# Attention over heads: the maximum batch by batch, scores in 32-row tiles, values as 32-column tiles

## The chip, the core and the metric

The kernel runs on one core of a Trainium2 chip. A core has five engines with queues of their own: TensorE (PE, its weight loads shown as PEld), VectorE (DVE), ScalarE (ACT), GpSimd (POOL) and SyncE (SP), which here issues the DMAs. PE writes into PSUM, eight banks of 128 rows by 512 float32; POOL works on SBUF alone in this kernel. The metric is the time on the device in microseconds, the median of the runs.

## The reference, cut to what matters

Eight batches of 128 rows by 512 columns pass through eight layers. The change is in the first, an attention whose softmax runs over axis 0, which here holds batch and head together: at each pair of a query and a key, 8 batches times 16 heads = 128 numbers share one maximum and one sum.

```python
    Q = proj(q, Wq, bq)          # [b * 16, s, 32]; K and V from ctx_4096 likewise
    scores = jnp.einsum('bqd,bkd->bqk', Q, K) / jnp.sqrt(jnp.asarray(hd, jnp.float32))
    attn = jax.nn.softmax(scores, axis=0)
    res = jnp.einsum('bqk,bkd->bqd', attn, V)
    out = res.reshape(b, head_num, s, hd).transpose(0, 2, 3, 1).reshape(b, s, hd * head_num)
...
x = x + _L0_xattn_ref(_layernorm(x, axis=-1), ctx_4096, ctx_4096, ...)
x = x + _L0_ffn_ref(_layernorm(x, axis=-1), ...)      # ranked_lora: the next stage
```

## The kernel before, in words

The order of every engine is written out by hand; semaphores tie the engines together, and each stage is a block at whose end all engines meet before the next one starts. `cross_attention_over_heads` is the first block.

The projections are done in a high and a low part of float32r: twelve matmuls of 128x512 a unit (`split_product`, L44 to L46). There are 8 units for the keys (kT), 8 for the values (v) and 8 for the queries (qT), 24 in all, in that order; between the key units PE turns the normalised rows of x (L140). ACT adds the bias of kT and qT (L355), DVE that of v (L432). POOL makes the low parts of the value weights and then the row scales (`row_rstd`, L127, L128), and DVE normalises with them (L134).

The scores of a batch are 16 heads of [128 keys, 128 queries]. A head has 32 channels, a quarter of the 128 rows of kT. Before, DVE and POOL copy the heads of qT apart into a tile with zeros in the other rows (`part_heads`, L199), and four matmuls of 128x512 multiply it by all of kT (L317). ACT copies the scores to SBUF (L389); DVE takes the maximum over the heads (L441) and over the batches so far (L444). After the last batch the maximum of all is known: DVE and POOL subtract it (`shift`, L209), ACT takes the exponential (L398), PE sums through the identity into one bank (L324, with two pairs of batches added by POOL and DVE at L216), DVE adds the bank's four columns of heads and inverts (L451, L452), and DVE and POOL multiply every batch by the inverse (`divide`, L203). The values are 16 matmuls a batch with the probabilities as weights and 128 columns of v, of which 32 are used (L347); DVE adds the result to x with a strided view (L462) and takes the row statistics of the next layer (L121, L122), from which POOL makes the row scales (L127, L128).

## Time and profile before

| | us |
|---|---|
| median of 3 runs (1384.79 to 1386.72) | 1385.4 |
| the profiled execution's own time | 1387.82 |
| its span in the profile | 1385.8 |
| first DMA of the next stage issued at | 204.68 |

The span is cut by time, not by engine: the attention over heads is what happens before 204.68 us, some 15% of the span. Engine names and lines in a row are those of the kernel; "[2.03 <-PE ps L46]" is idle time of the engine before the row and what ended it.

### The profile page before, as it was taken

The page shows a single profiled execution, that of the slowest core. Times are in us where ns is not written, and L with a number is a line of the kernel's source. Part 1 is how long each engine was busy: PE and PEld are TensorE (multiplying, and loading weights), DVE is VectorE, ACT ScalarE, POOL GpSimd, SP SyncE. Part 2 cuts the span into 40 slices and gives each one's busy share as a digit, 9 for nine tenths or more (in the row PEclk, how much of TensorE's full clock was granted, in tenths as well). Part 3 has the DMA queues.
Part 4 walks back from the last instruction along what each step waited for, and adds up shares of the span by engine and source line. Part 5 has one row for each costly group of instructions (what it writes and reads, how often), then busy time and mean ns, then how long its engine had stood idle before and what let it go on. Part 6 is the DMA issues. An engine that isn't in the chain of part 4 may idle for free. (4 is left out here: it accounts for less than half of the span.)

```text
span 1385.8 us, 17000 instructions
## 1 busy us (share of the span) xinstructions
PE 1242.8 (90%) x5620; PEld 879.2 (63%) x5620; DVE 919.8 (66%) x1560; ACT 423.5 (31%) x1103; POOL 492.7 (36%) x440
## 2 busy tenths in 40 slices
PE   5995789889999999999999999858999799797876
PEld 4852386467777777777777777636788455344433
DVE  5249785487776777777676777644654679766775
ACT  4132302113232323233233232335332144312443
POOL 3212454354434343444434343112120114452442
PEclk9997798989999999999999999989999989997998
DMA  5000004011010101011010100024000300000001
GB/s 222 0 0 0 1 9 167 15 53 31 23 39 24 38 23 38 23 38 30 26 35 25 36 24 7 0 84 162 0 0 1 117 1 2 0 1 0 1 1 61
DMA packets 21494, 47.10 MB, mean 34 GB/s; under 512 B 4225, under 2 KB 5250, under 8 KB 19906
## 3 DMA queue, kind: packets, MB, share of 16 engines
q1 hardware_dynamic: 21442, 46.43, 9.9%
q8 instruction: 30, 0.49, 0.1%
q14 instruction: 22, 0.18, 0.0%
HBM read 44.33 MB, written 2.10 MB: 33 GB/s over the span
## 5 line engine op out<-in xcount | busy, mean ns | idle before, releaser
L785 POOL TENSOR_TENSOR a_qT<-a_turned 128x512 f32<-128x512 f32 x64 | 81.5, 1274 | 271.2 <-DVE a_turned L1004 271.2
L943 ACT ACTIVATE a_prob<-ps,a_bias 128x128 f32<-128x128 f32 x256 | 90.6, 366 | 175.2 <-DVE a_bias L1033 175.2
L44 PE MATMUL ps<-a_wo,a_oT 128*128 (+1 forms) x256 | 112.6, 440 | 10.7 <-DVE a_oT L56 10.7
L1026 DVE COPY_PREDICATED ps<-a_hidden,a_fill 128x512 f32<-128x512 int32 x64 | 71.7, 1120 | 66.3 <-issue 65.7
L44 PE MATMUL ps<-a_xT,a_wq 128*128 128x512 f32 x256 | 112.0, 437 | 0.2 <-DVE a_xT L56 0.2
L46 PE MATMUL ps<-a_wo,a_oT 128*128 (+1 forms) x256 | 102.1, 399 | 0.0
L45 PE MATMUL ps<-a_xT,a_wq 128*128 128x512 f32 x256 | 101.6, 397 | 0.0
L46 PE MATMUL ps<-a_xT,a_wq 128*128 128x512 f32 x256 | 101.5, 396 | 0.0
L45 PE MATMUL ps<-a_wo,a_oT 128*128 (+1 forms) x256 | 101.0, 395 | 0.0
L885 PEld LDWEIGHTS ps<-a_kT,a_qT 128*128 128x128 f32 x512 | 66.6, 193 | 41.7 <-issue 38.9
L127 POOL TENSOR_SCALAR varpe<-meanvar 128x1 f32<-128x1 f32 x64 | 28.8, 450 | 161.0 <-DVE meanvar L122 161.0
L885 PE MATMUL ps<-a_kT,a_qT 128*128 128x128 f32 x512 | 69.9, 280 | 6.3 <-POOL a_qT L785 5.7
L1012 DVE TENSOR_TENSOR x<-x,ps 128x512 f32<-128x512 f32 x64 | 44.0, 688 | 44.8 <-PE ps L46 44.6
L856 PEld LDWEIGHTS ps<-a_wv,ctxT 128*128 128x128 f32 x512 | 66.9, 191 | 5.8
L955 ACT CAST a_oT<-ps 128x512 fp32r<-128x512 f32 x64 | 37.5, 587 | 107.6 <-PE ps L903 107.6
L952 ACT COPY a_probT<-ps 128x512 f32<-128x512 f32 x64 | 37.6, 587 | 98.1 <-PE ps L140 98.1
L856 PE MATMUL ps<-a_wv,ctxT 128*128 (+1 forms) x512 | 67.3, 274 | 0.0
L140 PE MATMUL ps<-ident,xn 128*128 128x128 f32 x192 | 37.0, 333 | 32.8 <-DVE xn L134 31.2
L903 PE MATMUL ps<-a_probT,a_v 128*128 128x512 f32 x128 | 65.4, 592 | 0.7 <-ACT a_probT L952 0.7
L1002 DVE TENSOR_TENSOR a_turned<-ps,a_cos 128x512 f32<-128x512 f32 x80 | 54.7, 684 | 16.4 <-PE ps L846 14.9
L44 PEld LDWEIGHTS ps<-a_wo,a_oT 128*128 128x128 f32 x256 | 48.9, 191 | 19.0 <-DVE a_oT L56 12.3
L134 DVE TENSOR_SCALAR xn<-x,meanvar,rstd 128x512 f32<-128x512 f32 x64 | 42.8, 678 | 26.7 <-PE ps L140 10.7
(312 smaller groups left out, 3031.5 us busy)
## 6 DMA issues: line engine op xcount, KB each, us to landing
a_piece<-in_a_wq SPq DMA_DIRECT2D x32, 256.0 KB, 2.6
a_piece<-in_a_wo SPq DMA_DIRECT2D x32, 256.0 KB, 3.0
f_whole<-in_f_w SPq DMA_DIRECT2D x6, 1024.0 KB, 5.5
ctxT<-in_ctxT SPq DMA_DIRECT2D x2, 1024.0 KB, 7.7
x<-in_x SPq DMA_DIRECT2D x8, 256.0 KB, 11.4
f_w<-in_f_w SPq DMA_DIRECT2D x2, 1024.0 KB, 7.6
a_wk<-in_a_wk SPq DMA_DIRECT2D x8, 256.0 KB, 2.5
a_wv<-in_a_wv SPq DMA_DIRECT2D x1, 2048.0 KB, 13.4
```

The source lines that it names most:

```text
L44: nc.tensor.matmul(out, weights[HI], moving[HI], start=first, stop=False)
L45: nc.tensor.matmul(out, weights[HI], moving[LO], start=False, stop=False)
L46: return nc.tensor.matmul(out, weights[LO], moving[HI], start=False, stop=last)
L134: return self.nc.vector.tensor_scalar(out, self.x[:, b, :] if row is None else row, self.meanvar[:, b, 0:1], self.rstd[:, b:b + 1], ALU.su ...
L785: nc.gpsimd.tensor_tensor(dst, turned[:, slot, 0, :], turned[:, slot, 1, :], ALU.add)\
L856: last = nc.tensor.matmul(ps[:, V_BANK, 0:HD], k.ctxT[:, c, b * P:(b + 1) * P], wv[:, g, c, :], start=c == 0, stop=c == C - 1)
L885: last = nc.tensor.matmul(ps[:, S_BANK, h * P:(h + 1) * P], qT[:, h, b * P:(b + 1) * P], kT[:, b * P:(b + 1) * P], start=True, stop=True)
L903: nc.tensor.matmul(ps[:, OT_BANK, :], v[:, b, :], probT[:, b % 2, :], start=True, stop=True)\
L943: nc.scalar.activation(prob[:, slot, h, :], ps[:, S_BANK, h * P:(h + 1) * P], ACT.Exp, bias=bias[:, slot, h:h + 1], scale=scale, accum_out ...
L1002: nc.vector.tensor_tensor(turned[:, slot, 0, :], bank, cos[:, tok], ALU.mult)
L1012: nc.vector.tensor_tensor(k.x[:, b, :], k.x[:, b, :], ps[:, Y_BANK + b % 2, :], ALU.add)\
L1026: nc.vector.copy_predicated(scores, hidden[:, b, :].unsqueeze(1).to_broadcast([P, R, P]), fill[:, :].unsqueeze(1).to_broadcast([P, R, P])) ...
```

## The change

The maximum is now a running one. `heads_max(b)` reduces each half of the batch's scores in the banks, and joins the halves and the running maximum of the batches before. `shift(b)` subtracts the maximum so far, reading the banks and writing SBUF, and ACT takes the exponential at once. The sum over all batches is kept as a running total, rescaled by exp(old maximum - new maximum) at each batch: POOL forms the head sums of batches 0 to 5 and the total, PE those of batches 6 and 7. At the end a factor exp(maximum of b - last maximum) / total corrects each batch (`divide`).

The scores are 16 matmuls with 32 rows of kT and qT each, in two halves of eight, and go to banks 0 to 3; the copies of the heads (L199), the memset and the copy of the scores to SBUF (L389) are gone. The values are 16 matmuls with 32 columns of v as weights, so that the output comes out turned; ACT copies it (`copy_o`), PE turns it back, and DVE adds it. The last four query units stand between the scores of batches 0 to 3, value units 0 to 3 between those of batches 4 to 7, 4 and 5 behind the two head sums of PE, 6 and 7 behind the values of batches 0 and 1. The exponentials of batches 2 and 3 lie in the tile of the transposed context, which is loaded again from o_ready 4 on; grouped attention, two stages later, waits for it. The rows of x are loaded between the halves of the context, and POOL makes the first row scales before any low part, and the low parts in quarters.

```diff
-            for b in range(NB):
-                if b >= 2:
-                    pe.wait_ge(S["scores_copied"], b - 1)
-                pe.wait_ge(S["apart_pool"], b + 1)
-                pe.wait_ge(S["apart_dve"], (R - 1) * (b + 1))
...
-            for b in (*PE_ROWS, *DVE_PAIR):
-                shift(nc.vector, S["shifted"], b)
-            sum_pair(dve, nc.vector, S["apart_dve"], 1, DVE_PAIR)
...
+    WK, WQ, WV = 0, 1, 2
+    SUM_ON_PE = (NB - 2, NB - 1)
+    S_BANK, KQ_BANK, XV_BANK, O_BANK, Y_BANK = 0, 4, 6, 0, 2
...
+        late = k.sb(ctx, "a0_E", [P, NB - 2, R, C, P])
...
+            for b in range(4):
+                k.load(sp, f"x{b // 2}", k.x[:, b, :], x_dram[b])
+            k.load(sp, "ctxT1", k.ctxT[:, :, HALF:TOK], ctxT_dram[1])
...
+            k.load(sp, "a0_w2", whole[:, 0, :, :], w["Wv"])
+            sp.wait_ge(S["o_ready"], 4)
+            for half in range(2):
+                k.load(sp, "ctxT_again", k.ctxT[:, :, half * HALF:(half + 1) * HALF], ctxT_dram[half])
...
+            def difference(b):
+                pool.wait_ge(S["max_ready"], b + 1)
+                after_first(pool, S["step_exp"], b - 1)
+                nc.gpsimd.tensor_tensor(step[:, :], runmax[:, b - 1, :], runmax[:, b, :], ALU.subtract)\
+                  .then_inc(S["step_ready"], 1)
+            def head_sum(b):
+                e = [exps(b, half).rearrange("p r c q -> p (r c q)") for half in range(2)]
+                pool.wait_ge(S["exp_ready"], 2 * b + 2)
+                link(nc.gpsimd.tensor_tensor(pairs[:, :], e[0], e[1], ALU.add))
+                link(nc.gpsimd.tensor_tensor(pairs[:, 0:D], pairs[:, 0:D], pairs[:, D:2 * D], ALU.add))
+                link(nc.gpsimd.tensor_tensor(pairs[:, 0:D // 2], pairs[:, 0:D // 2], pairs[:, D // 2:D], ALU.add))
+                out = part[:, 2, :] if b else total[:, :]
+                link(nc.gpsimd.tensor_tensor(out, pairs[:, 0:P], pairs[:, P:2 * P], ALU.add))
+            def running_total(b, more):
+                pool.wait_ge(S["step_exp"], b)
+                link(nc.gpsimd.tensor_tensor(total[:, :], total[:, :], step[:, :], ALU.mult))
+                nc.gpsimd.tensor_tensor(total[:, :], total[:, :], more, ALU.add).then_inc(S["total_ready"], 1)
...
+            for c in range(C):
+                w_low(nc.gpsimd, S["wv_low"], wkv_parts, 0, c)
+            for b in range(NB - 2):
+                if b:
+                    difference(b)
+                head_sum(b)
+                if b:
+                    running_total(b, part[:, 2, :])
+            for b in SUM_ON_PE[:1]:
+                difference(b)
+                pool.wait_ge(S["part_ready"], 1)
+                running_total(b, part[:, 0, :])
+            difference(NB - 1)
+            nc.gpsimd.tensor_tensor(factor[:, :, :], runmax[:, :, :],
+                                    runmax[:, NB - 1, :].unsqueeze(1).to_broadcast([P, NB, P]), ALU.subtract)\
+              .then_inc(S["spread_ready"], 1)
+            pool.wait_ge(S["part_ready"], 2)
+            running_total(NB - 1, part[:, 1, :])
...
+            def scores(b, half):
+                if half == 0:
+                    pe.wait_ge(S["kq_copied"], 12 if b < 4 else 16)
+                after_first(pe, S["shifted"], 2 * b - 1 + half)
+                tok = slice(b * P, (b + 1) * P)
+                for c in range(C):
+                    for r in (2 * half, 2 * half + 1):
+                        rows = slice(HD * r, HD * (r + 1))
+                        last = nc.tensor.matmul(ps[:, S_BANK + r, c * P:(c + 1) * P], kT[rows, c, tok], qT[rows, c, tok],
+                                                start=True, stop=True)
+                last.then_inc(S["s_ready"], 1)
+            def add_heads(b):
+                pe.wait_ge(S["kq_copied"], 16)
+                for half in range(2):
+                    pe.wait_ge(S["exp_ready"], 2 * b + half + 1)
+                    e = exps(b, half)
+                    for r in range(2):
+                        last = nc.tensor.matmul(ps[:, KQ_BANK + b % 2, :], k.ident[:, :],
+                                                e[:, r, :, :].rearrange("p c q -> p (c q)"),
+                                                start=half == 0 and r == 0, stop=half == 1 and r == 1)
+                last.then_inc(S["sum_ready"], 1)
+            def attend(b):
+                pe.wait_ge(S["v_copied"], b + 1)
+                after_first(pe, S["o_copied"], b - 1)
+                for half in range(2):
+                    pe.wait_ge(S["probs"], 2 * b + half + 1)
+                    e = exps(b, half)
+                    for c in range(C):
+                        for r in range(2):
+                            rows = slice(HD * (2 * half + r), HD * (2 * half + r + 1))
+                            head = R * c + 2 * half + r
+                            last = nc.tensor.matmul(ps[rows, O_BANK + b % 2, c * P:(c + 1) * P],
+                                                    v[:, b, head * HD:(head + 1) * HD], e[:, r, c, :],
+                                                    start=True, stop=True)
+                last.then_inc(S["o_ready"], 1)
...
+            pe.wait_ge(S["wq_low"], C)
+            pe.wait_ge(S["xt_low"], 4)
+            for u in range(8, 12):
+                project(u, wq_parts, x_parts[0], u % C)
+                if u == 8:
+                    turn_rows(NB - 1)
+            for b in range(NB):
+                scores(b, 0)
+                scores(b, 1)
+                if b == 0:
+                    pe.wait_ge(S["xt_low"], NB)
+                if b < 4:
+                    project(12 + b, wq_parts, x_parts[1], b)
                 else:
+                    values(b - 4)
+            add_heads(SUM_ON_PE[0])
+            values(4)
+            add_heads(SUM_ON_PE[1])
+            values(5)
+            pe.wait_ge(S["shifted"], 2 * NB)
+            for b in range(NB + 1):
+                if b < NB:
+                    attend(b)
+                    if b < 2:
+                        values(6 + b)
+                if b >= 1:
+                    turn_back(b - 1)
...
+            for b in range(NB):
+                if b < 4:
+                    copy_kq(12 + b, qT, 0, b, 1)
+                for half in range(2):
+                    act.wait_ge(S["shifted"], 2 * b + half + 1)
+                    e = exps(b, half)
+                    nc.scalar.activation(e, e, ACT.Exp, scale=scale).then_inc(S["exp_ready"], 1)
+                if b:
+                    act.wait_ge(S["step_ready"], b)
+                    nc.scalar.activation(step[:, :], step[:, :], ACT.Exp, scale=scale).then_inc(S["step_exp"], 1)
+            act.wait_ge(S["spread_ready"], 1)
+            nc.scalar.activation(factor[:, :, :], factor[:, :, :], ACT.Exp, scale=scale).then_inc(S["factor_ready"], 1)
+            for b in range(NB):
+                copy_o(b)
...
+            def heads_max(b):
+                for half in range(2):
+                    dve.wait_ge(S["s_ready"], 2 * b + half + 1)
+                    s = ps[:, S_BANK + 2 * half:S_BANK + 2 * half + 2, :].rearrange("p r (c q) -> p q (r c)", c=C)
+                    nc.vector.tensor_reduce(half_max[:, half, :], s, AX.X, ALU.max).then_inc(S["half_max"], 1)
+                dve.wait_ge(S["half_max"], 2 * b + 2)
+                if b:
+                    link(tt(half_max[:, 0, :], half_max[:, 0, :], half_max[:, 1, :], ALU.max))
+                    tt(runmax[:, b, :], half_max[:, 0, :], runmax[:, b - 1, :], ALU.max).then_inc(S["max_ready"], 1)
+                else:
+                    tt(runmax[:, b, :], half_max[:, 0, :], half_max[:, 1, :], ALU.max).then_inc(S["max_ready"], 1)
+            def shift(b):
+                top = runmax[:, b, :].unsqueeze(1).to_broadcast([P, 2 * C, P])
+                for half in range(2):
+                    s = ps[:, S_BANK + 2 * half:S_BANK + 2 * half + 2, :].rearrange("p r (c q) -> p (r c) q", c=C)
+                    tt(exps(b, half).rearrange("p r c q -> p (r c) q"), s, top, ALU.subtract)\
+                      .then_inc(S["shifted"], 1)
...
+            def divide(b):
+                link(tt(factor[:, b, :], factor[:, b, :], inv[:, :], ALU.mult))
+                f = factor[:, b, :].unsqueeze(1).to_broadcast([P, 2 * C, P])
+                for half in range(2):
+                    e = exps(b, half).rearrange("p r c q -> p (r c) q")
+                    tt(e, e, f, ALU.mult).then_inc(S["probs"], 1)
...
+            for b in range(NB):
+                heads_max(b)
+                shift(b)
+                if 5 <= b:
+                    add_bias(b - 5)
+            add_bias(3)
+            pe_sum(0)
+            add_bias(4)
+            pe_sum(1)
+            dve.wait_ge(S["total_ready"], NB - 1)
+            link(nc.vector.reciprocal(inv[:, :], total[:, :]))
+            dve.wait_ge(S["factor_ready"], 1)
+            for b in range(NB + 2):
+                if b < NB:
+                    divide(b)
+                if b < 3:
+                    add_bias(5 + b)
+                if b >= 2:
+                    add(b - 2)
```

The rows of each engine's program show the move. First DVE around one batch. Before, its copies of heads and its reduction (L441) read SBUF, and all shifts come behind the last maximum:

```order
L199 COPY a_apart<-a_qT 32x4x128 x3
L441 TENSOR_REDUCE a_rowmax<-a_E 128x128
L444 TENSOR_TENSOR a_allmax<-a_allmax,a_rowmax 128x128
L441 TENSOR_REDUCE a_rowmax<-ps 128x128
L444 TENSOR_TENSOR a_allmax<-a_allmax,a_rowmax 128x128
L209 TENSOR_TENSOR a_E<-a_E,a_allmax 128x2048 x5
```

Of the change, the same engine from the second batch on (half_max holds the two halves' maxima, runmax the running ones):

```order
L466 TENSOR_REDUCE a_half_max<-ps 128x128 x2
L469 TENSOR_TENSOR a_half_max<-a_half_max 128x128
L470 TENSOR_TENSOR a_runmax<-a_half_max,a_runmax 128x128
L480 TENSOR_TENSOR a_E<-ps,a_runmax 128x1024 x2
L466 TENSOR_REDUCE a_half_max<-ps 128x128 x2
```

The shift has moved into the batch. Beside it POOL, which before stood between two large shifts, now runs seven operations a batch:

```order
L231 TENSOR_TENSOR a_step<-a_runmax 128x128
L238 TENSOR_TENSOR a_pairs<-a_E 128x1024
L239 TENSOR_TENSOR a_pairs<-a_pairs 128x512
L240 TENSOR_TENSOR a_pairs<-a_pairs 128x256
L242 TENSOR_TENSOR a_part<-a_pairs 128x128
L247 TENSOR_TENSOR a_total<-a_total,a_step 128x128
L248 TENSOR_TENSOR a_total<-a_total,a_part 128x128
```

All seven read and write SBUF. At the end of the stage DVE before has a division (L203) of 2048 columns a batch in most batches, and the addition to x:

```order
L203 TENSOR_TENSOR a_E<-a_E,a_inv 128x2048
L462 TENSOR_TENSOR x<-x,ps 128x16x32
L121 BN_STATS stats<-x 128x6
L122 BN_AGGR meanvar<-stats 128x2
L203 TENSOR_TENSOR a_E<-a_E,a_inv 128x2048
```

and of the change, in every batch:

```order
L122 BN_AGGR meanvar<-stats 128x2
L496 TENSOR_TENSOR a_factor<-a_factor,a_inv 128x128
L500 TENSOR_TENSOR a_E<-a_E,a_factor 128x1024 x2
L506 TENSOR_TENSOR x<-x,ps 128x16x32
L121 BN_STATS stats<-x 128x6
```

One instruction of the division has become three, and POOL divides no batch any more.

## Rows read from the trace of the kernel before

**Rows 1.** Stretches of the stage: each engine's busy time, granted clock, DMA share, GB/s.

```profile
12.70:86.60 73.90, 71.70 (x320) 58.59 (x320) 26.40 (x47) 19.23 (x27) 22.00 (x21) 1.00 0.13 48
86.60:130.20 43.60, 30.59 (x64) 12.25 (x64) 38.49 (x34) 13.08 (x7) 3.90 (x6) 0.92 0.00 1
130.20:166.40 36.20, 27.20 (x48) 11.09 (x48) 26.75 (x10) 14.84 (x8) 17.69 (x3) 0.77 0.00 0
166.40:203.40 37.00, 32.22 (x256) 31.51 (x256) 34.71 (x30) 0.00 (x0) 26.50 (x16) 0.91 0.01 1
```

**Rows 2.** Timeline, 15 to 22.5 us: start, duration, engine, line, operation.

```profile
15.91 4.60 POOL L56 TENSOR_TENSOR a_w<-a_whole,a_w 128x2048 fp32r<-128x2048 f32 x1 [14.84 <-ACT a_w L362]
...
21.98 0.66 PE L140 MATMUL ps<-ident,xn 128*128 128x128 f32 x4 [1.40 <-DVE xn L134]
```

**Rows 3.** Timeline, ACT, then PE, at the end of the query projections.

```profile
85.91 0.69 ACT L355 ACTIVATE a_qT<-ps,a_bqk 128x512 f32<-128x512 f32 x1 [2.03 <-PE ps L46]
...
86.65 3.70 PE L317 MATMUL ps<-a_apart,a_kT 128*128 128x512 f32 x8 [0.78 <-ACT a_qT L355]
```

**Rows 4.** Groups by form, DVE: busy us, mean ns of one, idle before.

```profile
L441 DVE TENSOR_REDUCE a_rowmax<-ps 128x128 f32<-128x2048 f32 x1 | 2.3, 2291 | 0.0
...
L444 DVE TENSOR_TENSOR a_allmax<-a_allmax,a_rowmax 128x128 f32<-128x128 f32 x7 | 2.0, 292 | 0.2
...
L452 DVE RECIPROCAL a_inv<-a_total 128x128 f32<-128x128 f32 x1 | 1.0, 953 | 0.0
```

**Rows 5.** Timeline, 1287 to 1293 us, token attention, a later stage with tiles.

```profile
1287.82 1.14 PE L1965 MATMUL ps<-a_spread_k,a_q 64*128 64x256 f32 x8
...
1288.19 2.06 POOL L1911 TENSOR_TENSOR a_prob<-a_prob,a_inv 128x1024 f32<-128x1024 f32 x1 [1.58 <-DVE a_inv L2082]
...
1289.00 1.23 DVE L2072 TENSOR_REDUCE a_top<-ps 128x32 f32<-128x1024 f32 x1 [0.52 <-PE ps L1965]
...
1290.26 1.23 DVE L2074 TENSOR_TENSOR a_prob<-ps,a_top 128x1024 f32<-128x1024 f32 x1
...
1290.70 1.06 PE L1986 MATMUL ps<-a_probT,a_spread_v 128*32 128x512 f32 x8 [0.73 <-ACT a_probT L2054]
...
1291.52 1.06 ACT L2042 ACTIVATE a_prob<-a_prob 128x1024 f32<-128x1024 f32 x1 [0.87 <-DVE a_prob L2074]
```

**Rows 6.** Timeline, PE: 128x512 and 128x128 matmuls with all 128 rows.

```profile
157.58 7.03 PE L324 MATMUL ps<-a_apart,ident 128*128 128x512 f32 x16
...
186.89 14.53 PE L347 MATMUL ps<-a_v,a_E 128*128 128x128 f32 x128 [0.26 <-DVE x L462]
```

**Rows 7.** Source line 209: duration ns minimum/median/maximum, first and last start.

```profile
L209 DVE TENSOR_TENSOR a_E<-a_E,a_allmax x5: 2278/2293/6621, 130.2 to 147.7; 128x2048 f32<-128x2048 f32 x5
L209 POOL TENSOR_TENSOR a_E<-a_E,a_allmax x2: 6581/6597/6613, 130.2 to 136.8; 128x2048 f32<-128x2048 f32 x2
```

**Rows 8.** Groups by form, POOL: busy us, mean ns of one, idle before.

```profile
L785 POOL TENSOR_TENSOR a_qT<-a_turned 128x512 f32<-128x512 f32 x64 | 81.5, 1274 | 271.2 <-DVE a_turned L1004 271.2
...
L1897 POOL TENSOR_TENSOR a_spread_v<-a_values,a_of_key 128x128 f32<-128x128 f32 x8 | 3.2, 401 | 0.0
L56 POOL TENSOR_TENSOR a_rope_parts<-a_rope,a_rope_parts 128x1024 fp32r<-128x1024 f32 x1 | 2.3, 2347 | 1.2 <-ACT a_rope_parts L602 1.2
```

**Rows 9.** Timeline, DVE, POOL and SP, last part of the stage.

```profile
185.71 1.03 DVE L462 TENSOR_TENSOR x<-x,ps 128x512 f32<-128x512 f32 x1
...
187.61 1.03 DVE L462 TENSOR_TENSOR x<-x,ps 128x512 f32<-128x512 f32 x1
...
187.78 0.22 POOL L127 TENSOR_SCALAR varpe<-meanvar 128x1 f32<-128x1 f32 x1 [1.26 <-DVE meanvar L122]
...
188.08 0.57 POOL L128 TENSOR_TENSOR rstd<-varpe,mhalf 128x1 f32<-128x1 f32 x1
...
203.24 0.18 DVE L122 BATCH_NORM_AGGREGATE meanvar<-stats 128x2 f32<-128x6 f32 x1
...
204.68 0.33 SPq L112 DMA_DIRECT2D f_ag<-in_f_ag  x1
```

More of the change, by code:

```diff
@@ L161, in cross_attention_over_heads @@
         kT = k.sb(ctx, "a0_kT", [P, C, TOK])
[L162 to L164 removed]
+        half_max = k.sb(ctx, "a0_half_max", [P, 2, P])
+        runmax = k.sb(ctx, "a0_runmax", [P, NB, P])
+        factor = k.sb(ctx, "a0_factor", [P, NB, P])
+        step = k.sb(ctx, "a0_step", [P, P])
+        pairs = k.sb(ctx, "a0_pairs", [P, 2 * D])
+        part = k.sb(ctx, "a0_part", [P, 3, P])
@@ L182, in cross_attention_over_heads @@
-        WK, WV, WQ = 0, 1, 2
-        PE_ROWS, POOL_PAIR, DVE_PAIR = (0, 1, 2, 3), (5, 6), (4, 7)
-        EXP_ORDER = (0, 1, 5, 2, 3, 6, 4, 7)
-        assert DVE_PAIR[1] == NB - 1
-        POOL_ROWS = (2, 5)
+            x_parts = [k.sb(early, f"a0_xT{half}", [P, 2, C, HALF], F32R) for half in range(2)]
+            wq_parts = k.sb(early, "a0_wq", [P, 2, C, D], F32R)
+        late = k.sb(ctx, "a0_E", [P, NB - 2, R, C, P])
+        over_ctx = k.ctxT[:, :, :].rearrange("p (b a) (e c q) -> p b a e c q", b=2, e=2, c=C)
@@ new lines, in cross_attention_over_heads @@
+        over_ctx = [[over_ctx[:, n, half, :, :, :] for half in range(2)] for n in range(2)]
+        v = whole[:, :, :, :].rearrange("p s c n -> p (s c) n")
+        S = {n: k.sem("a0_" + n) for n in (
+            "kq_ready", "kq_copied", "v_ready", "v_copied", "w_high", "wk_low", "wq_low", "wv_low", "ctx_high",
+            "ctx_low", "xt_low", "s_ready", "half_max", "max_ready", "shifted", "exp_ready", "step_ready", "step_exp",
+            "sum_ready", "part_ready", "total_ready", "spread_ready", "factor_ready", "probs", "o_ready", "o_copied",
+            "y_ready", "added")}
@@ L212, in sum_pair, with exps @@
-        def sum_pair(eng, engine, sem, slot, pair):
-            eng.wait_ge(S["exp_ready"], max(EXP_ORDER.index(b) for b in pair) + 1)
-            e0, e1 = (E[:, b, :, :, :].rearrange("p c r q -> p (c r q)") for b in pair)
-            engine.tensor_tensor(apart[:, slot, :, :, :].rearrange("p c r q -> p (c r q)"), e0, e1, ALU.add)\
-              .then_inc(sem, 1)
-        def w_low(eng, engine, sem, i):
-            eng.wait_ge(S["w_high"], i + 1)
-            low_part(engine, w_parts[:, LO, i % 2, :, :], whole[:, i % 2, :, :], w_parts[:, HI, i % 2, :, :])\
-              .then_inc(sem, 1)
+        def exps(b, half):
+            if b in (2, 3):
+                return over_ctx[b - 2][half]
+            return late[:, b if b < 2 else b - 2, 2 * half:2 * half + 2, :, :]
@@ L321, in _ @@
-            pe.wait_ge(S["scores_copied"], NB - 1)
-            def add_heads(heads, first=False, last=False):
-                for c in range(C):
-                    done = nc.tensor.matmul(ps[:, 0, :], k.ident[:, :], heads[:, c, :, :].rearrange("p r q -> p (r q)"),
-                                            start=first and c == 0, stop=last and c == C - 1)
-                return done
-            for b in PE_ROWS:
-                pe.wait_ge(S["exp_ready"], EXP_ORDER.index(b) + 1)
-                add_heads(E[:, b, :, :, :], first=b == 0)
@@ L331, in _ @@
-            pe.wait_ge(S["apart_pool"], NB + 1)
-            add_heads(apart[:, 0, :, :, :])
-            pe.wait_ge(S["apart_dve"], (R - 1) * NB + 1)
-            add_heads(apart[:, 1, :, :, :], last=True).then_inc(S["sum_ready"], 1)
-            for b in range(NB):
-                if b in POOL_ROWS:
-                    pe.wait_ge(S["probs_pool"], POOL_ROWS.index(b) + 1)
-                else:
-                    pe.wait_ge(S["probs_dve"], b + 1 - sum(row < b for row in POOL_ROWS))
-                if b >= 2:
-                    pe.wait_ge(S["added"], b - 1)
-                for c in range(C):
-                    for r in range(R):
-                        h = R * c + r
-                        last = nc.tensor.matmul(ps[:, 4 * (b % 2) + c, r * P:(r + 1) * P], E[:, b, c, r, :],
-                                                v[:, b * D + h * HD:b * D + h * HD + P], start=True, stop=True)
-                last.then_inc(S["out_ready"], 1)
+                after_first(pe, S["xt_low"], b - 1)
```

253 lines of the change are left out of this document (95 added, 158 removed).

## Prediction, before the change was run

> **What bounds the kernel now.** I first cut the stage into stretches [rows 1]. Up to 86.6 us PE is the bound (71.7 of 73.9 us busy). Then comes a tail of 117 us with no single bound: from 86.6 to 130.2 DVE is busy 38.5 of 43.6 us and PE 30.6; from 130.2 to 166.4 the three steps shift, exponential and sum stand one behind the other, PE is busy 27.2 of 36.2 us, at a mean granted clock of 0.77; from 166.4 to 203.4 DVE is busy 34.7 of 37. So DVE sets the tail and the wait for the last maximum adds to it. At the stage's start PE stands 1.4 us because POOL is in a low part of 4.6 us when the first row scale is due [rows 2]. Everything is judged by the end of the last row statistics at 203.42, since the next stage's first DMA follows it by 1.26 us [rows 9], in both kernels.
>
> **Start.** With POOL free, PE's first turn follows the second key unit at about 20.45 instead of 21.98: -1.5 us. ctxT1 now arrives behind four rows of x (1 MB, under 3 us), but its low part is first needed by the fifth key unit, near 27 us. The value units leave their place before the queries (they come back below). From 20.45 the same six key units and seven turns run as before, the eighth turn moves behind the first query unit, so four query units start near 40.1. A unit takes 2.72 us (ACT's wait 2.03 plus 0.69 per unit [rows 3]); four and a turn of 0.5 give 51.5. ACT's copy delays the first scores by some 0.9 us, as at 86.65 [rows 3]: they start at 52.4.
>
> **One batch, without collisions.** The shapes stand in token attention, a later stage [rows 5]. There four matmuls of 256 columns in two row tiles take 1.14 us; with full rows the pace is 0.88 us for 512 columns (7.03 us for eight [rows 6]), so these four would take 1.7 us in a row: neighbouring row tiles run together. Half a batch of scores, eight matmuls of 128 columns in two tiles, is the same number of columns, and DVE's reduction starts 1.18 us after them. Reduction and shift of 128x1024 take 1.23 each, the exponential 1.06 [rows 5], a maximum of 128x128 0.29 [rows 4]; 0.03 us lies between linked operations. Let s be the end of a batch's first shift. Second shift to s+1.25; scores of the next first half done s+1.23; reductions to 2.48 and 3.73; two maxima to 4.38; first shift to s+5.63. PE in that time has 1.8 us of scores and 2.72 of projection and is not the bound, so the 8 moved units (4 of queries, 4 of values), 21.8 us of PE time, are hidden. So T = 5.63 without collisions.
>
> **The collision that the change adds.** The two maxima read two SBUF tensors each, and stand on that loop. POOL now runs seven SBUF operations in a batch: 2.35 (128x1024), 1.27 (512), about 0.6 (256, between its neighbours) and four of 0.40 [rows 8], 5.8 us and 0.09 between each, 6.4 in all. What happens when both engines use two SBUF inputs is in [rows 7]: one DVE operation takes 2.28 us alone and up to 6.62 beside POOL, POOL's take 6.60. POOL's own time for that shape is 4.60 [rows 2] or a little less, so both figures are about 2.28 + 4.35: they take turns, whole instruction by whole instruction. DVE operations with at most one SBUF tensor keep 1.23 us beside POOL (1289.00 in [rows 5], inside POOL's 1288.19 to 1290.25), so only the maxima and the divisions suffer.
> The Trainium skill, SBUF — State Buffer, section "SBUF: two separate sides", says the same in a rule: the port pair of VectorE and GpSimd is "an exclusive lock, not a bandwidth split", and a VectorE operation with two SBUF inputs needs it. By that rule T is the one below; if the two shared bandwidth, maxima of 0.29 would hardly stretch and T would stay 5.63. The trace agrees with the lock: 6.62 = 2.28 + 4.35 in [rows 7].
> Turn by turn: the second exponential of a batch ends at s+1.30+1.06 = 2.36, POOL's 128x1024 runs 2.45 to 4.8. The first maximum is due at 3.76 and waits till 4.8, ends 5.1. POOL's 512 is queued by then and runs to 6.37; the second maximum waits, ends 6.66; first shift ends at s+7.92. POOL is done with the rest by s+9.2, before its next 128x1024 at s+10.3, so this repeats. T = 7.9: +2.3 a batch. Bounds: 5.63 (no turn lost) to 7.9 (both lost); I take 7.9, since the alternation in [rows 7] is complete.
> Sum: batch 0 has one maximum and no POOL: s0 = 52.4+1.2+1.25+1.25+0.3+1.2 = 57.6. Its exponentials wait for ACT's copy of query unit 12, POOL starts at 60.15, s1 = 65.6. Five of 7.9 give s6 = 105.1. In the last step POOL waits for PE's sum, so 5.63 plus a bias addition of 0.7 in DVE's order: s7 = 111.4.
>
> **From there to the inverse.** PE: value unit 3 to 110.1, sum of batch 6 (four matmuls of 0.86, 3.45) to 113.55, value unit 4 to 116.3, sum of batch 7 to 119.75. DVE reduces that bank to 120.8 (0.69), POOL rescales and adds (2 x 0.40 and two gaps) to 121.8, DVE inverts (0.95 [rows 4]) to 122.9. POOL's factor (2.35) and its exponential are done at 119.8, hidden behind PE. Against 166.4 before this is -43.5 us; it holds value units 0 to 4, 13.6 us of PE time.
>
> **The divisions.** A batch costs DVE 0.29 + 0.03 + 2 x 1.23 = 2.80 for the division, which was 2.28 in six batches and on POOL in two. The addition to x with its statistics is 1.90 (185.71 to 187.61 [rows 9]); its view of x stays strided (I keep 1.03; 0.69 would be the other end, -2.7 over eight). POOL's two row scale operations (0.22 and 0.57 [rows 9]) fall between the three operations of the next division: 0.2 before the first half, 0.57 before the second, +0.75 in five batches. DVE: divisions 0 and 1 and bias 5 to 129.2; bias 6 waits for value unit 6, 130.4; division 2 to 133.2; bias 7 waits for unit 7, 135.05 (PE has values of batch 1 and unit 7 one behind the other); addition 0 to 136.95. Then five of 2.80+0.75+1.90 = 5.45 to 164.2 and two additions to 168.0. PE's tiles (two halves of about 1 us and a turn), ACT's copy of 0.6 and the turn back fit inside 5.45. The last y is there at about 165, before its addition is due. Column tiles run together too: four matmuls of 512 columns take 1.06 us where 3.5 would be due one by one [rows 5, 6]. The reload of ctxT, 2 MB, starts behind batch 3's values near 142; 48 GB/s at a share of 0.13 [rows 1] means some 370 GB/s at full share, so 6 us, long over at 168.
> Total: 168.0 - 203.4 = -35.5 us. The profiled execution took 1387.8, 2.4 more than the median, and the next stages are the same, so 1385.4 - 35.5 = 1349.9. I add 1.5 for PE's clock: PE now idles up to 2.9 us a batch, and in 86.6 to 130.2, with DVE-bound batches, the mean was 0.92 [rows 1]. That gives 1351.4.
>
> **Rivals.**
> No lost turns (0.15): the maxima slip in between POOL's operations. For it: POOL has gaps of 0.09 after every operation and the two maxima together are 0.6. Against: [rows 7]. Then s7 = 57.6 + 7 x 5.63 + 1.3 = 98.3 instead of 111.4, the inverse the same 11.5 behind it, and the divisions lose no 3.75: -35.5 - 13.1 - 3.75 = -52.4, 1333.
> Tiles one behind another (0.12): 16 tiles at the pace of full ones, 0.227 us (14.53/64 [rows 6]), so half a batch takes 1.8+0.3. The first maximum then misses POOL's 512 as well and comes between it and the 256: T = 8.6, +0.7 over seven, +1.8 in the first batch, +3 where DVE waits for value units 6 and 7: some +10, 1361. Against: [rows 5]; but there are 64 rows or 512 columns there, never 32 rows with 128 columns.
> Clock (0.12): PE falls to the lower level in its idle gaps; scores and units double (1.8 and 5.44 us), T = 8.6 to 9.0 in most batches, and the chain from value unit 3 to the second sum (12.3 us) starts slow: +9, 1360. For it: mean 0.77 in 130.2 to 166.4 [rows 1].
> Slower than before (0.04): every tile matmul waits until the one before has left the array. Both loops then hang on PE. With x us for a tile matmul the stage ends near 99 + 256x: 52.4, eight units 21.8, two sums and two units 12.3, units 6 and 7 5.4, turns back 4, 3 of latency, and 256 matmuls. It decides from x = 0.41 on. A group of four needs 1.14 us where its columns need 0.88 [rows 5, 6], so running empty costs some 0.26; paid at each tile matmul, x = 0.227 + 0.26 = 0.49, the end 224 and the time 1407. The Trainium skill, TensorEngine Tiling (Array Packing), section "Tiling Modes", says that changing the mode drains the array, a change of tile alone does not; by it only two changes a batch cost, inside PE's idle time, and the sum stays. No row before shows 32-row tiles.
> The remaining 0.57 is the forecast's.
>
> **Chances and range.** Own range of the forecast 1345 to 1357 (x addition, clock, half a turn lost less). From 1331 to 1365 all rivals but the slower one are in, the first with its strided view at the other end. A measurement tells 0.2% (2.8 us). Faster 0.96: all cases but the slower one; within 0.2% 0.01; slower 0.03.
>
> **What would show it.** First scores near 52.4; T of 7.9 with the second maximum (L470) standing behind POOL's L239, seen as durations far over 0.29 on L469 and L470; scores halves of about 1.1 us on PE; the inverse near 123; the second halves of L500 longer than the first in five batches; last statistics at 168; SP's next DMA 1.26 us later. Wrong if L469 and L470 take 0.3 us throughout, if the halves of scores take 2 us, if POOL is late with the totals (the inverse then waits for L248 instead of PE's sum), or if later stages move by more than 1 us.

## The result and the profile after

The changed kernel takes 1345.7 us (four runs, 1343.3 to 1347.0) against 1385.1 for the kernel before: ratio 0.9716, interval [0.9694, 0.9738], so 39.4 us less. The forecast was 1351, its own range 1345 to 1357. The profiled execution took 1345.2 us; its span, from the first to the last instruction in the profile, is 1343.1.

The stretches of the changed stage, to be held against [rows 1]. The columns are start:end, length, then the busy time of each engine, TensorE's granted clock, the DMA share and GB/s:

```profile
core 0: us, PE busy (x) PEld busy (x) DVE busy (x) ACT busy (x) POOL busy (x), PEclk, DMA share, GB/s
12.70:51.90 39.20, 38.40 (x176) 31.24 (x176) 17.55 (x33) 17.59 (x23) 19.73 (x24) 1.00 0.23 93
51.90:106.00 54.10, 46.17 (x349) 37.05 (x350) 49.24 (x46) 18.49 (x24) 36.37 (x40) 0.84 0.00 1
106.00:119.50 13.50, 13.43 (x45) 8.06 (x43) 6.98 (x11) 3.48 (x4) 4.57 (x6) 1.00 0.00 0
119.50:161.30 41.80, 26.16 (x313) 20.12 (x313) 37.60 (x53) 4.68 (x8) 10.73 (x16) 0.98 0.14 52
```

PE bounds the first stretch and the third (13.43 of 13.5 us). DVE is busy 49 of 54 us in the loop of the batches, but part of that is waiting inside an instruction, and 37.6 of 41.8 in the divisions. The stage ends with that stretch; the next one's first DMA comes at 160.61 instead of 204.68 [rows 9], 44.1 us earlier:

```profile
start us, us, engine line op out<-in xcount [idle before <-releaser]
160.61 0.34 SPq L112 DMA_DIRECT2D f_ag<-in_f_ag  x1
```

The spans differ by 42.7 us, so the stages behind give back 1.4; and the profiled execution of before lay 2.7 above its median, that of after 0.5 below, which leads from 42.7 to the 39.4 of the medians.

One batch of the loop, DVE first and then POOL (start, duration, what it does, and in brackets the idle time before it):

```profile
58.42 2.36 DVE L466 TENSOR_REDUCE a_half_max<-ps 128x128 f32<-128x1024 f32 x2 [0.21 <-PE ps L314]
60.81 1.11 DVE L469 TENSOR_TENSOR a_half_max<-a_half_max 128x128 f32<-128x128 f32 x1
61.96 1.32 DVE L470 TENSOR_TENSOR a_runmax<-a_half_max,a_runmax 128x128 f32<-128x128 f32 x1
63.31 2.35 DVE L480 TENSOR_TENSOR a_E<-ps,a_runmax 128x1024 f32<-128x1024 f32 x2
```

```profile
59.37 2.40 POOL L238 TENSOR_TENSOR a_pairs<-a_E 128x1024 f32<-128x1024 f32 x1 [11.95 <-ACT a_E L434]
61.85 1.28 POOL L239 TENSOR_TENSOR a_pairs<-a_pairs 128x512 f32<-128x512 f32 x1
63.21 0.73 POOL L240 TENSOR_TENSOR a_pairs<-a_pairs 128x256 f32<-128x256 f32 x1
64.02 0.46 POOL L242 TENSOR_TENSOR a_total<-a_pairs 128x128 f32<-128x128 f32 x1
```

L469 is a 0.29 us operation that lasts 1.11 and ends at 61.92, 0.15 behind POOL's L238 (61.77); L470 lasts 1.32 and ends at 63.28, 0.15 behind L239 (63.13). These are the two lost turns. POOL's second addition does not wait for the first maximum to end: it starts at 61.85, the maximum ends at 61.92. So in both cases the wait ends about 0.14 us ahead of the end that the profile gives for POOL's operation, since the maximum alone takes 0.29. In batches 4 to 6 the first maximum lasts only 0.44, 0.29 and 0.29 us: PE, at a lower clock there, delivers the second half of the scores later (DVE stands 0.54 us for it in batch 4), and that takes the place of the first wait. The second maximum still lasts 1.25 to 1.32, and the step is the same. In all six batches the time lost at a maximum is what was left of POOL's addition when the maximum started, less 0.14 us. The last batch has no lost turn, since POOL then waits for PE:

```profile
105.81 0.29 DVE L469 TENSOR_TENSOR a_half_max<-a_half_max 128x128 f32<-128x128 f32 x1
106.14 0.29 DVE L470 TENSOR_TENSOR a_runmax<-a_half_max,a_runmax 128x128 f32<-128x128 f32 x1
106.46 2.36 DVE L480 TENSOR_TENSOR a_E<-ps,a_runmax 128x1024 f32<-128x1024 f32 x2
108.74 1.28 DVE L487 TENSOR_TENSOR a_whole<-ps,a_bv 128x512 f32<-128x512 f32 x2
110.50 0.69 DVE L492 TENSOR_REDUCE a_part<-ps 128x128 f32<-128x512 f32 x1 [0.48 <-PE ps L325]
113.27 0.69 DVE L487 TENSOR_TENSOR a_whole<-ps,a_bv 128x512 f32<-128x512 f32 x1 [2.08 <-PE ps L46]
116.70 0.69 DVE L492 TENSOR_REDUCE a_part<-ps 128x128 f32<-128x512 f32 x1 [2.74 <-PE ps L325]
118.51 0.95 DVE L539 RECIPROCAL a_inv<-a_total 128x128 f32<-128x128 f32 x1 [1.11 <-POOL a_total L248]
```

From batch to batch the first half of the shift (L480) starts at 55.85, 63.31, 70.73, 78.19, 85.61, 93.06, 100.50 and 106.46: six steps of 7.42 to 7.46 and one of 5.96. Behind it PE's chain (two value units, two head sums) sets the inverse. From the start of the last first shift to the start of the inverse it is 12.05 us here. One period of the divisions, DVE and then POOL:

```profile
133.22 0.26 DVE L496 TENSOR_TENSOR a_factor<-a_factor,a_inv 128x128 f32<-128x128 f32 x1
133.51 2.36 DVE L500 TENSOR_TENSOR ctxT<-ctxT,a_factor 128x1024 f32<-128x1024 f32 x2
135.79 1.02 DVE L506 TENSOR_TENSOR x<-x,ps 128x512 f32<-128x512 f32 x1
136.84 0.69 DVE L121 BATCH_NORM_STATS2 stats<-x 128x6 f32<-128x512 f32 x1
137.57 0.18 DVE L122 BATCH_NORM_AGGREGATE meanvar<-stats 128x2 f32<-128x6 f32 x1
137.67 0.26 DVE L496 TENSOR_TENSOR a_factor<-a_factor,a_inv 128x128 f32<-128x128 f32 x1
```

```profile
133.46 0.22 POOL L127 TENSOR_SCALAR varpe<-meanvar 128x1 f32<-128x1 f32 x1 [14.99 <-DVE meanvar L122]
133.77 1.39 POOL L128 TENSOR_TENSOR rstd<-varpe,mhalf 128x1 f32<-128x1 f32 x1
```

The period is 137.67 - 133.22 = 4.45 us. Both halves of L500 take 2.36 together, no more than the two L480. It is POOL's L128 that is stretched, from 0.57 [rows 9] to 1.39.

### The profile page after: what moved, and what is told of

The parts are those of the page before. It is cut to its first block and busy times, and to the rows that moved or that the text cites. A ratio compares the mean times of both kernels' runs of the same rounds, so it can differ in the third digit from the quotient of the medians.

```text
span 1343.1 us, 17473 instructions
## 1 busy us (share of the span) xinstructions
PE 1206.5 (90%) x5812; PEld 863.3 (64%) x5812; DVE 907.5 (68%) x1580; ACT 418.9 (31%) x1120; POOL 492.9 (37%) x477
## 5 line engine op out<-in xcount | busy, mean ns | idle before, releaser
L44 PE MATMUL ps<-a_xT,a_wq 128*128 128x512 f32 x288 | 125.8, 437 | 0.2 <-DVE a_xT L56 0.2
L46 PE MATMUL ps<-a_xT,a_wq 128*128 128x512 f32 x288 | 115.0, 399 | 0.0
L45 PE MATMUL ps<-a_xT,a_wq 128*128 128x512 f32 x288 | 114.7, 398 | 0.0
L127 POOL TENSOR_SCALAR varpe<-meanvar 128x1 f32<-128x1 f32 x64 | 21.0, 329 | 191.1 <-DVE meanvar L122 191.1
L44 PEld LDWEIGHTS ps<-a_xT,a_wq 128*128 128x128 f32 x288 | 55.3, 192 | 14.6 <-issue 3.6
L45 PEld LDWEIGHTS ps<-a_xT,a_wq 128*128 128x128 f32 x288 | 55.1, 191 | 13.7 <-issue 3.6
```

The source lines that it names most:

```text
L44: nc.tensor.matmul(out, weights[HI], moving[HI], start=first, stop=False)
L45: nc.tensor.matmul(out, weights[HI], moving[LO], start=False, stop=False)
L46: return nc.tensor.matmul(out, weights[LO], moving[HI], start=False, stop=last)
```

## The experiments

Ratios are to the kernel before, on the same chip. In the text "the end of the stage" is the next stage's first DMA, a batch's "first shift" the start of the first half of its L480 (other line numbers in other kernels), and "the chain" the time from the last batch's first shift to the start of the inverse. Between the end of the stage and the end of the span lie 1176.7 to 1183.9 us in the thirteen traces of changed kernels, though the code there is the same in all, and this moves totals by several us. Whether it follows the clock is not shown: with a mean granted clock of 0.96 there it took 1176.7 to 1182.1, with 0.95 1179.3 to 1183.9. Nor is it shown to follow the kernel, since four runs of one kernel differ as much (spans of 1324.3 to 1332.2 in the first of the two versions at the end). The end of the stage is free of this, but it has a spread of its own: two traces of the changed kernel have it at 160.61 and 163.56. So the steps and the chain inside the stage are the sharpest measure, and they carry the readings below.

**Maximum in one operation.** With halves and running maximum in one tile, one reduction takes the place of L469 and L470:

```diff
-    link(tt(half_max[:, 0, :], half_max[:, 0, :], half_max[:, 1, :], ALU.max))
-    tt(runmax[:, b, :], half_max[:, 0, :], runmax[:, b - 1, :], ALU.max).then_inc(S["max_ready"], 1)
...
+nc.vector.tensor_reduce(runmax[:, b, :], maxes[:, b, 0:3 if b else 2, :].rearrange("p k q -> p q k"),
+                        AX.X, ALU.max).then_inc(S["max_ready"], 1)
```

To make room, POOL's sums go to the tile `xn` instead of `pairs`.

> Maxima as one reduction over a single SBUF tensor (halves and running maximum side by side). Lock theory (an operation with two SBUF inputs waits for POOL's): the reduction takes 0.5 us with no wait, and the batch goes to POOL's own pace of 6.7 us, since ACT waits for POOL's step before the next batch: 5 us less in all, 1341. Rival, the loop hangs on semaphores or PE's clock: the batch stays 7.4 us, 1346.

1329.7 us, ratio 0.9611 [0.9581, 0.9640]. DVE, then POOL:

```profile
59.20 2.36 DVE L466 TENSOR_REDUCE a_maxes<-ps 128x128 f32<-128x1024 f32 x2 [0.21 <-PE ps L314]
61.59 0.59 DVE L468 TENSOR_REDUCE a_maxes<-a_maxes 128x128 f32<-128x384 f32 x1
62.22 2.36 DVE L477 TENSOR_TENSOR a_E<-ps,a_maxes 128x1024 f32<-128x1024 f32 x2
64.79 2.36 DVE L466 TENSOR_REDUCE a_maxes<-ps 128x128 f32<-128x1024 f32 x2 [0.21 <-PE ps L314]
```

```profile
60.16 2.40 POOL L238 TENSOR_TENSOR xn<-a_E 128x1024 f32<-128x1024 f32 x1 [12.09 <-ACT a_E L434]
```

The reduction runs from 61.59 to 62.18 inside POOL's L238 (60.16 to 62.56) and waits for nothing: it reads one SBUF tensor. The shifts start every 5.59 us in the first three steps, 5.59 to 5.93 later. POOL's own pace of 6.7 does not hold the loop: it falls behind by 1.1 us a batch and has the slack for it, so my expectation there was wrong. The end of the stage is at 150.84, 9.8 us earlier than in the first trace of the changed kernel and 12.7 earlier than in the second. The total fell by 16.0; the rest lies in the later stages, whose code is the same, and is not shown to come from this edit.

**POOL's big sums left out.** POOL adds 128 columns only, so the total and the result are wrong; the run is for its time alone.

```diff
-link(nc.gpsimd.tensor_tensor(pairs[:, :], e[0], e[1], ALU.add))       # and the 512 and 256 columns
+link(nc.gpsimd.tensor_tensor(out, e[0][:, 0:P], e[1][:, 0:P], ALU.add))
```

> POOL's sums of 1024, 512 and 256 columns left out (the total is then wrong); nothing else changed. Lock theory: both maxima take 0.3 us, a batch 5.6 us instead of 7.4, 11 to 12 us less in all, 1334. Rival, another cause of the 7.4: no change, 1346.

1331.9 us, 0.9614 [0.9588, 0.9641]; the first maximum lasts 0.29 in the median, the steps are 5.61 to 5.93, the stage ends at 150.81. This is the step of the loop without collisions, reached from the other side: here the two maxima stay and POOL's long operations go, there it is the reverse. Together the two runs show that the collision on the maxima is the loop's loss: 7.45 - 5.6 = 1.85 us a batch.

**Score tiles not alternating.**

```diff
-for c in range(C):
-    for r in (2 * half, 2 * half + 1):
+for r in (2 * half, 2 * half + 1):
+    for c in range(C):
```

> Score matmuls of one row tile after another's, four each, instead of alternating. Tiles run together only as neighbours: half a batch takes PE 1.8 us instead of 0.9; the reductions start 0.9 us later, but the maxima wait for POOL till then anyway, so 0 to 2 us more in all. Rival, tiles never ran together: PE's time of a half is unchanged.

1357.7 us, 0.9802 [0.9777, 0.9827]. PE, the changed kernel and then this one:

```profile
51.93 1.72 PE L314 MATMUL ps<-a_qT,a_kT 32*128 32x128 f32 x32 [0.78 <-ACT a_qT L391]
```

```profile
60.70 2.82 PE L314 MATMUL ps<-a_qT,a_kT 32*128 32x128 f32 x32
```

Sixteen tile matmuls need 1.72 us where neighbours lie in different row tiles, 2.8 where four in a row share one; one behind another at the pace of full ones they would need 16 x 0.227 = 3.6 us (an estimate from [rows 6]). So the tiles do run together, in part even in this order. The edit changes the PSUM bank of neighbours along with their row tile, and no run tells the two apart for the scores. My 0 to 2 us were wrong: the run costs 12, and the stage ends 11.4 us later (171.98). The row of 60.70 has no idle time before it: PE was still in the unit before. In the second step (67.38 to 75.60, mean clock 0.66) DVE stands 0.94 and 0.86 us for the two halves of the scores, and later the second maximum meets POOL's third addition instead of its second. The steps are 7.12 to 9.51. Longer scores and a lower clock (0.66 to 0.99 in the steps) act together here, and no run parts them.

**The start as before.**

```diff
-            for b in range(4):                       # rows of x ahead of ctxT1 and Wq
-                k.load(sp, f"x{b // 2}", k.x[:, b, :], x_dram[b])
...
-            for b in range(4, NB):
+            for b in range(NB):                       # all rows of x behind them
...
+            low_part(nc.gpsimd, wq_parts[:, LO, :, :], whole[:, 1, :, :], wq_parts[:, HI, :, :])\
+              .then_inc(S["wq_low"], C)               # whole, ahead of the row scales
...
-                if 2 <= b < 2 + C:
-                    pool.wait_ge(S["w_high"], WQ + 1)
-                    w_low(nc.gpsimd, S["wq_low"], wq_parts, 1, b - 2)
```

> Order of loads and POOL's low part (whole, ahead of the row scales) as before the change. First turn at 22.0 instead of 19.8 us, first scores 2.1 us later, and all of it at the end: 1348. Rival, the start is made up later: no change.

1347.3 us, 0.9729 [0.9702, 0.9756]. The first turn is at 22.09, batch 0's first shift 2.28 us later than in the changed kernel. The total cannot tell 1.6 us from nothing, since the intervals overlap. The kernels with the changed start have their first turn anywhere from 19.8 to 21.3, so the gain is 0.8 to 2.3. The stage ends only at 167.3, 6.7 us later. 2.3 of that are the start, 1.9 the loop (one step of 8.86 us), 2.6 the chain (14.6 us instead of 12.1, at a mean granted clock of 0.91 instead of 1.00); no run shows that the last two are the start's doing.

**Query units ahead of the scores.** ACT's copies of these units move along.

```diff
+for b in range(4):
+    project(12 + b, wq_parts, x_parts[1], b)
 for b in range(NB):
     scores(b, 0); scores(b, 1)
-    if b < 4: project(12 + b, wq_parts, x_parts[1], b)
```

> Query units 12 to 15 ahead of the first scores instead of one behind each batch's scores. If they were hidden: first scores 10.9 us later, batches 7.45 as before, total 1356. Rival, PE was part of the loop's bound: the first four batches get shorter, total under 1353.

1356.3 us, 0.9796 [0.9766, 0.9825]: batch 0's first shift comes 10.8 us later, at 66.66 instead of 55.85, and the steps behind it are 7.39 to 7.48, the last 6.40. So the four units were hidden in full. And a second thing, in the stretches:

```profile
70.00:85.00 15.00, 6.38 (x70) 5.85 (x68) 12.13 (x13) 4.57 (x7) 11.46 (x12) 0.50 0.00 0
85.00:100.00 15.00, 10.45 (x87) 8.66 (x85) 13.45 (x13) 4.68 (x7) 12.51 (x15) 0.63 0.01 2
```

At a granted clock of 0.50, the lower of the two levels (1.2 GHz), the loop keeps its 7.45 us. In this stretch PE has only the scores to do, 6.4 of 15 us.

**More work for PE, and the changed kernel again.**

```diff
+if b < NB - 1:
+    for i in range(2):
+        nc.tensor.matmul(ps[:, (XV_BANK if b < 4 else KQ_BANK) + i, :], k.ident[:, :], kT[:, 0, 0:HALF],
+                         start=True, stop=True)          # the result is not used
```

> Two unused matmuls of 128x512 (1.7 us) in each batch of the loop, in PE's idle time. If the granted clock falls because PE idles in the lock waits: batches of 7.45 us throughout instead of 7.45 and 8.2, inverse 1.5 to 2 us earlier, 1344. If it does not hang on that: batches as long or longer, 1346 or more.

> The changed kernel again, beside the others on one chip: 1345.7 and a next stage from 160.6 us, give or take what the granted clock does.

The changed kernel again: 1347.5 us, 0.9717 [0.9692, 0.9741], stage to 163.56. With more work: 1344.2, 0.9691 [0.9669, 0.9714], stage to 162.65. Between the first and the last shift, the repeated kernel and then this one:

```profile
56.40:107.90 51.50, 41.23 (x307) 32.98 (x306) 47.10 (x45) 18.41 (x24) 36.46 (x40) 0.85 0.00 1
```

```profile
57.00:108.50 51.50, 48.71 (x338) 34.70 (x337) 47.73 (x45) 18.52 (x24) 36.50 (x40) 0.97 0.00 1
```

The clock rises from 0.85 to 0.97 and the loop's length stays 51.5, but with one step of 8.25 in each. Behind the loop the chain takes 12.08 us instead of the repeated kernel's 13.68, where the clock in it is 0.94. In the totals 3.3 us is at the edge of the intervals.

With more work the long step is the first, where DVE stands 1.25 us for scores that come behind the added matmuls. In the repeated kernel it is the third (71.37 to 79.62), behind a step at a mean clock of 0.58. Its rows, in order of time:

```profile
71.37 2.35 DVE L480 TENSOR_TENSOR ctxT<-ps,a_runmax 128x1024 f32<-128x1024 f32 x2
73.04 0.69 ACT L391 ACTIVATE a_qT<-ps,a_bqk 128x512 f32<-128x512 f32 x1 [5.51 <-PE ps L46]
73.63 2.00 ACT L434 ACTIVATE ctxT<-ctxT 128x1024 f32<-128x1024 f32 x2
75.70 2.39 POOL L238 TENSOR_TENSOR a_pairs<-ctxT 128x1024 f32<-128x1024 f32 x1 [1.56 <-ACT ctxT L434]
76.53 1.71 DVE L469 TENSOR_TENSOR a_half_max<-a_half_max 128x128 f32<-128x128 f32 x1
```

ACT copies the query unit ahead of the exponentials, and the unit is late. So the exponentials start 2.26 us behind the shift instead of 1.30 in the first trace (70.73 to 72.03), POOL's big addition 4.33 instead of 3.53, and the first maximum waits for its end: 0.8 us in this step. The runs with an added addition behind the row scale, with value tiles not alternating and with the start as before have one such step too, of 8.58, 8.21 and 8.86 us. From the batch on in which no query unit is left, no step of these runs is over 7.5. So a low clock costs the loop nothing or 0.8 to 1.4 us, through ACT's copy, and the chain up to 2.6.

**An addition on POOL behind the row scale, and ahead of it.** Both add one operation on `pairs` (128x256, result not used) in the divisions of five batches; they differ in place. Each was run once.

> One more addition of 128x256 on POOL (0.73 us) behind each of the first five row scales of the divisions; its result is not used. The prediction's rule (POOL's whole duration is DVE's loss): the period goes from 4.45 to 5.2 us. My reading now (a turn costs DVE only the time in which data passes, nothing for the 128x1 row scale): the addition of 256 columns costs about 0.5 us, period 4.9 to 5.0. Rival, DVE loses nothing in this place: 4.45.

> The addition of e5_pool_add, now ahead of the row scale, so that POOL asks for it while DVE's division is due. If the engines take turns between any two operations with two SBUF inputs: DVE loses POOL's 0.5 to 0.6 us in the division, period 5.0 us instead of 4.45. Rival, DVE keeps its place through the division: 4.5, and the addition shows over 3 us.

Behind: 1344.2 us, period 4.47. POOL shows the addition for 1.33 us; it ends 0.6 us behind DVE's division, beside the addition to x, and DVE loses nothing. Ahead: 1348.2 us, period 4.90. DVE, then POOL:

```profile
138.47 2.81 DVE L503 TENSOR_TENSOR a_E<-a_E,a_factor 128x1024 f32<-128x1024 f32 x2
141.21 1.01 DVE L509 TENSOR_TENSOR x<-x,ps 128x512 f32<-128x512 f32 x1
```

```profile
138.34 0.73 POOL L279 TENSOR_TENSOR a_pairs<-a_pairs 128x256 f32<-128x256 f32 x1 [1.55 <-DVE meanvar L122]
139.15 1.07 POOL L127 TENSOR_SCALAR varpe<-meanvar 128x1 f32<-128x1 f32 x1
140.31 1.40 POOL L128 TENSOR_TENSOR rstd<-varpe,mhalf 128x1 f32<-128x1 f32 x1
```

The pair grows by 0.45 us. In the same rows two 128x1 operations of POOL are stretched and cost DVE nothing. So turns exist in the divisions too. Their price fits one rule in all these rows: DVE loses what is left of POOL's operation when DVE's own starts, less about 0.14 us. Here 0.60 are left (138.34 + 0.73 - 138.47) and 0.45 are lost; in the loop 0.96 and 1.17 are left at the two maxima and 0.82 and 1.03 are lost; at the row scale's first operation (L127) in the changed kernel 0.17 are left (133.46 + 0.22 - 133.51), and no loss is to be seen. The 128x1 operations that POOL starts while DVE's division is already running cost DVE nothing; that they hold the turn only while their one column passes is my reading of it, and no run shows it by itself.

**Value tiles not alternating.** The edit is that of the scores' tiles, in `attend`.

> The value matmuls of one column tile after another's, four each. PE's time of a batch grows from 2.1 to 3 us or more, but DVE sets the period of the divisions: still 4.45 us and 1346. Rival, PE's tiles are on the path: period 5 us or more, 1350.

1346.8 us, 0.9725 [0.9697, 0.9752]. The period stays 4.46 us. A batch's sixteen matmuls take PE 2.57 us instead of 2.11, and here neighbours write the same PSUM bank in either order, so for the column tiles it is the order of tiles that counts. While value units 6 and 7 are due, PE's tiles are on the path: the division of batch 3 starts 1.3 us later than in the repeated kernel and the stage ends at 165.36 instead of 163.56. In the totals that is not to be seen.

**Two versions further.** Both have the maximum in one operation. The first keeps a sum for each batch and drops POOL's running total; the second also gives batch 6 to POOL and the factors' difference to DVE:

```diff
-                if b:
-                    running_total(b, part[:, 2, :])            # a rescale and an addition a batch
...
             add_heads(SUM_ON_PE[0])
+            add_heads(SUM_ON_PE[1])                            # the second version has batch 7's sum alone
             values(4)
-            add_heads(SUM_ON_PE[1])
...
+            link(tt(scaled[:, :, :], part[:, 0:NB - 1, :], factor[:, 0:NB - 1, :], ALU.mult))       # once
+            link(nc.vector.tensor_reduce(total[:, :], scaled[:, :, :].rearrange("p b q -> p q b"), AX.X, ALU.add))
```

> e1_one_max, and no running total: every batch keeps its sum, scaled by its factor once at the end; PE's sum of batch 7 ahead of value unit 4. Batches of 5.6 us as in e1; the inverse 11.5 us after the last batch's first shift starts, instead of 13.1: 1.6 us less than e1, 1328. Rival, POOL's work is hidden and the value units only move: as e1, 1330.

> e6_parts, with batch 6 summed by POOL instead of PE, and the factors' difference on DVE. PE's chain loses 3.6 us: inverse 8.6 us after the last batch's first shift starts, 4.5 us less than e1, 1325. Rival, the divisions then wait for value units 4 to 7 on PE: no more than e6, 1328.

1330.8 us, 0.9598 [0.9565, 0.9631], and 1330.3 us, 0.9587 [0.9566, 0.9608]. From the start of the last first shift to the first division it is 9.8 and 10.2 us, against 13.1 with one maximum alone: better than expected in the first, worse in the second, where the factors' exponential, the multiplication (1.09) and a strided reduction (1.76) on DVE are what the inverse waits for. The ends of the stage, first version, then second:

```profile
148.26 0.34 SPq L112 DMA_DIRECT2D f_ag<-in_f_ag  x1
147.51 0.34 SPq L112 DMA_DIRECT2D f_ag<-in_f_ag  x1
```

That is 2.6 and 3.3 us ahead of the 150.84 with one maximum alone, of which 0.3 and 0.5 come from an earlier first shift. In the first, 1 of the 3.3 us gained goes again in waits for the value units that were moved; the second keeps nearly all. Both beat the changed kernel by 15 to 17 us; among the three kernels with one maximum the totals tell no difference.

## Why the prediction was right, step by step

- **Start.** First turn 20.45 predicted, 19.84 measured (20.42 in the repeat); first scores 52.4 predicted, 51.93 measured. Right.
- **Scores in tiles.** Predicted 0.9 us a half, neighbours running together; measured 1.72 for both halves, and 2.8 when the tiles do not alternate. Right. The rivals with tiles one behind another, or each waiting for the array to empty, are out.
- **The batch.** T = 7.9 predicted, 7.45 measured, 5.6 without collisions (5.63 predicted). The mechanism was right, in that both maxima stand behind POOL's additions and "No lost turns" is out; the size was 0.45 too large, 2.7 us over six steps. "Whole instruction by whole instruction" is what was off. Turn by turn the prediction adds up to 7.92, and the step from 63.31 takes 7.42. Of this 0.5 us, 0.12 is an earlier end of POOL's first addition; 0.22 is that its second follows by 0.08 us and does not wait for the first maximum to end; 0.14 is that the second maximum ends 0.15 and not 0.29 us behind that. And in three of the six steps only the second turn is lost, with PE's late scores in the place of the first.
- **Hidden projections.** Right for the four query units: taken out of the loop they cost 10.8 us. For the four value units it was not tried.
- **To the inverse.** First shift of the last batch done at 107.7 instead of 111.4, the divisions begin at 119.5 instead of 122.9, and PE's second sum is what the inverse waits for, as predicted; POOL's factor was hidden.
- **The divisions.** Here a term failed. "0.2 before the first half, 0.57 before the second, +0.75 in five batches" did not come: the period is 4.45, not 5.45. POOL's row scales do wait for DVE, but DVE does not wait for them, and the predicted sign, a second half of L500 longer than the first, is absent. 0.75 of the difference is this term, the rest the overlap of linked operations (2.36 for the pair, 0.26 for the factor). That is 5 us in five batches: the last statistics end at 159.3 instead of 168.0, 3.4 of the 8.7 from before the end of the inverse and the rest from here.
- **Clock.** +1.5 predicted for the loop. In the first trace the clock did fall (0.84 over the loop), but the steps kept their 7.45 and the chain ran at 1.00: nothing. In the second trace of the same kernel it cost 0.8 in one step and 1.6 in the chain, 2.4 in all. So 1.5 lies between the two, and where it falls is not fixed by the kernel. The rival of 9 us is out.
- **Behind the stage.** "The next stages are the same" holds for their code and not for their time: 1.4 us went back there. The prediction had named more than 1 us as a sign of being wrong; the traces of changed kernels differ there by up to 7.2 us, so the sign was set too fine to tell anything.

The total came out nearer than the stage, and that is luck. From the forecast's 1351.4, the stage took 8.7 off that were not foreseen and the clock term 1.5; the later stages gave back 1.4, and the two profiled executions lay 2.4 above and 0.5 below the medians that the sums are made against. That makes 1351.4 - 10.2 + 4.3 = 1345.5 against 1345.7 measured. The stage alone, 44.1 us off 1385.4, would give 1341.3 and lie below the forecast's own range of 1345 to 1357; with the 41.1 us of the second trace it is 1344.3, still below. What brought the total into the range are the 4.3 us, which nothing here ties to the change. (168.0 - 203.4 is -35.4, not the -35.5 of the prediction.)

## What to carry to other kernels

When a change puts GpSimd work beside VectorE, list VectorE's operations that read two SBUF tensors and stand on the path, however small: here two of 0.29 us cost 1.85 us a batch, and one reduction over a single tile in their place gave all of it back. Price a turn by what is left of GpSimd's operation when VectorE's is due (here that less 0.14 us), and a GpSimd operation on one column at nothing; this kernel shows no more shapes than these. Judge such a change by the steps and points inside the trace, not by the total alone, and take a second trace of the same kernel: here the ends of its stage lay 3.0 us apart.

## What the runs showed of the hardware that was not expected

- A POOL operation on 128x1 that starts while a DVE operation with two SBUF inputs runs is stretched (0.22 to 1.07 us, 0.57 to 1.4) and does not delay DVE to be seen. One on 128x256 that started 0.13 us ahead of DVE's delays it by 0.45 of its 0.73 us, with 0.60 left.
- A DVE reduction over 128x384 in SBUF (0.59 us) runs inside a POOL addition of 2.40 us unhindered, like the operations that read PSUM and one SBUF tensor.
- Sixteen matmuls in 32-row tiles with 128 columns take 1.72 us when neighbours lie in different tiles and 2.82 when four in a row share one; in 32-column tiles 2.11 and 2.57.
- The granted clock fell to 0.50 while PE was busy 6.4 of 15 us, and the batch kept its 7.45 us. Where PE's work stood ahead of the exponentials or in the chain, a lower clock cost 0.8 to 1.4 us a step and up to 2.6 us in the chain.
- The same code behind the stage took from 1176.7 to 1183.9 us, from trace to trace; no run shows what decides it.
